# New instruction orders for the first five tiles of an attention and gate kernel on eight cores

### What is the reference?

```python
xn = _layernorm(x, axis=-1)
# s: attention in windows of 64 tokens
qkv = (xw @ W_qkv).reshape(B * nw, WINDOW, 3, NUM_HEADS, HEAD_DIM)
q = _layernorm(q, ln_gamma, ln_beta)
k = _layernorm(k, ln_gamma, ln_beta)
attn = softmax(einsum('bqhd,bkhd->bhqk', q * SCALE, k))
out = einsum('bhqk,bkhd->bqhd', attn, v).reshape(B * nw, WINDOW, C)
s = out @ W_proj + b_proj
# g: the gate
g = _silu(einsum('bsi,oi->bso', xn, sign(weight)))
x = x + s * g
```

### Which lines change?

The five lists get new orders, mainly for tiles 0 to 7 and for 13 to 15; tiles 9 to 12 keep theirs but for single places. In the DMA list (`SP_ORDER`) x of tile 0 goes ahead of the first gate piece, and `stq.13`, a piece of k, is the first q or k piece, among the gate's pieces. In POOL's list the v loads stand between the subtractions, the second one at the place of `dv1.15`. On ScalarE two signs precede `lnx.0`. One wait is added, for a stage buffer that shares its memory with kT; the heads of the lists are shown, up to the first places of q and v.

```diff
 PE_ORDER = """
-xnT.0 f0_0.0 xnT.1 f0_1.0 xnT.2 f0_0.1 xnT.3 f0_1.1 f0_0.2 f0_1.2 f0_2.2 f0_2.1 f0_3.2 f0_0.3 f0_1.3 f0_2.0 f0_3.0
-f0_3.1 f0_2.3 f1_0.1 f0_3.3 f1_0.2 f1_1.2 f1_0.3 f1_1.3 f1_1.1 f1_2.1 xnT.4 f1_2.3 f1_0.0 f1_1.0 f1_3.1 f1_2.0 f1_2.2
-f1_3.2 f0.4 f1_3.3 f1_3.0 f1.4 q0.3 q0.0 q0.2 q0.1 q1.3 q1.0 q1.1 q1.2 qT.0 qT.3 q1.4 q0.4 k1.0 k1.2 qT.1 v0.1 k0.0
-k0.2 k1.1 v0.4 kT.0 k0.4 kT.2 sc.0 k1.3 v1.0 qT.2 qT.4 k0.1 k1.4 sc.2 v1.1 kT.1 v0.0 k0.3 sc.1 kT.4 xnT.5 v0.2 v1.2
+xnT.0 f0_0.0 f0_1.0 xnT.1 xnT.2 f0_0.1 xnT.3 f0_0.2 f1_0.2 f0_1.2 f0_1.1 f0_2.0 f0_3.0 f0_2.1 f0_3.1 f0_2.2 f0_3.2
+f1_0.1 f1_0.0 f0_0.3 f1_1.1 f1_2.1 f1_1.2 xnT.4 f0_1.3 f1_1.0 f1_3.1 f1_2.2 f1_3.2 f1_2.0 f1_3.0 f1.4 f1_0.3 f0_2.3
+f1_1.3 f1_2.3 f1_3.3 f0_3.3 f0.4 q0.3 q0.4 q0.1 q0.0 q1.3 q1.0 q1.1 q0.2 qT.3 q1.2 v0.1 qT.1 q1.4 qT.0 k1.3 k1.2 qT.2
+k1.0 qT.4 k0.0 k0.2 v1.0 k0.4 kT.0 v0.4 sc.0 kT.2 xnT.5 k0.1 v0.0 sc.2 k1.1 q1.5 k0.3 v1.2 kT.1 av.0 q0.5 kT.3 sc.1
...
 ACT_ORDER = """
-sg.0 lnx.0 rsx.0 xnTe.0 lnx.1 lnx.2 rsx.1 rsx.2 sg.4 lnx.3 rsx.3 sg.1 lnx.4 rsx.4 xnTe.1 sg.5 xnTe.2 sg.2 xnTe.3 sg.3
+sg.0 sg.1 lnx.0 rsx.0 xnTe.0 lnx.1 lnx.2 rsx.1 rsx.2 sg.3 sg.4 lnx.3 xnTe.1 rsx.3 sg.6 xnTe.2 xnTe.3 sg.2 lnx.4 rsx.4
...
 DVE_ORDER = """
-bn.0 agg.0 bn.1 xn.0 bn.2 agg.1 agg.2 bn.3 xn.2 agg.3 bn.4 xn.1 agg.4 wr.0 xn.3 xn.4 wr.1 wr.4 wr.3 wr.6 wr.2 wr.13
+bn.0 agg.0 bn.1 xn.0 bn.2 agg.1 agg.2 bn.3 xn.1 xn.2 agg.3 xn.3 wr.13 bn.4 agg.4 wr.4 xn.4 wr.0 wr.3 wr.6 wr.1 wr.2
...
 POOL_ORDER = """
-gs.0 wm.0 ws.0 wm.1 ws.1 wm.4 ws.4 wm.3 ws.3 wm.6 ws.6 wm.2 ws.2 wm.13 ws.13 wm.5 ws.5 wm.7 ws.7 dv0.15 wm.11 ws.11
-wm.8 ws.8 wm.15 ws.15 wm.12 ws.12 wm.14 ws.14 wm.10 ws.10 dp1.10 dv1.103 wm.9 ws.9 dp0.9 gm1.0 ga1.0 gm0.0 ga0.0 gm1.1
+gs.0 wm.13 ws.13 wm.4 ws.4 wm.0 ws.0 wm.3 ws.3 wm.6 ws.6 wm.1 ws.1 wm.2 ws.2 dv0.10 wm.7 ws.7 wm.5 ws.5 dv1.15 wm.14
+ws.14 wm.10 ws.10 wm.8 ws.8 wm.9 ws.9 wm.15 ws.15 wm.12 ws.12 dp1.12 dp0.12 wm.11 ws.11 gm1.0 ga1.0 gm0.0 ga0.0 gm1.1
...
 SP_ORDER = """
-stf.0 x.0 x.1 x.2 stf.4 x.3 x.4 stf.1 stq.0 stf.5 stf.2 stf.3 stq.1 stq.4 stf.6 stq.3 stf.7 stq.6 stq.2 stq.13 stq.7
-stq.5 stq.11 stq.8 stq.14 x.5 stq.15 stq.12 stq.10 stq.9 c.1 dP.0 dv.1 dv.0 dP.1 dP.2 da.0 dv.2 dP.3 da.1 dq.5 y.0
+x.0 stf.0 x.1 stf.1 x.2 x.3 stf.3 stf.4 stf.6 stq.13 x.4 stf.2 stq.4 stq.0 stf.5 stq.3 stf.7 stq.6 stq.1 stq.2 stq.7
+stq.9 stq.5 stq.10 stq.14 stq.8 stq.15 stq.12 c.1 stq.11 x.5 dP.0 dv.0 dP.2 da.0 dq.5 dP.1 dv.1 dv.2 dP.3 da.1 y.0
...
                     back = R if h == 'q' else RK
                     if t >= back:
                         sync.wait_ge(done_t, CT[('sc', t - back)])
+                    if h == 'k':
+                        wait_unstaged(sync, 'kT', t)
```

More of the change, by code:

```diff
@@ L41 @@
 PE_ORDER = """
-xnT.0 f0_0.0 xnT.1 f0_1.0 xnT.2 f0_0.1 xnT.3 f0_1.1 f0_0.2 f0_1.2 f0_2.2 f0_2.1 f0_3.2 f0_0.3 f0_1.3 f0_2.0 f0_3.0
-f0_3.1 f0_2.3 f1_0.1 f0_3.3 f1_0.2 f1_1.2 f1_0.3 f1_1.3 f1_1.1 f1_2.1 xnT.4 f1_2.3 f1_0.0 f1_1.0 f1_3.1 f1_2.0 f1_2.2
-f1_3.2 f0.4 f1_3.3 f1_3.0 f1.4 q0.3 q0.0 q0.2 q0.1 q1.3 q1.0 q1.1 q1.2 qT.0 qT.3 q1.4 q0.4 k1.0 k1.2 qT.1 v0.1 k0.0
-k0.2 k1.1 v0.4 kT.0 k0.4 kT.2 sc.0 k1.3 v1.0 qT.2 qT.4 k0.1 k1.4 sc.2 v1.1 kT.1 v0.0 k0.3 sc.1 kT.4 xnT.5 v0.2 v1.2
-kT.3 av.0 q0.5 sc.3 k1.5 q1.5 p1.0 av.1 p0.0 f1.5 f0.5 av.2 k0.5 v0.5 sc.4 p1.1 p0.1 v1.4 v0.3 p1.2 sc.5 v1.5 p0.2
@@ L47 @@
-v1.3 f0.6 q1.6 av.4 v1.6 av.3 q0.6 k0.6 p0.4 k1.6 p1.3 k1.7 v0.6 p1.4 f1.6 sc.6 p0.3 q1.7 k0.7 q0.7 v0.7 av.6 v1.7
-f1.7 av.5 f0.7 p1.6 p0.6 q0.8 p1.5 p0.5 q1.8 sc.7 k0.8 k1.8 v0.8 v1.8 av.7 f0.8 f1.8 q0.9 q1.9 sc.8 k0.9 k1.9 p0.7
+xnT.0 f0_0.0 f0_1.0 xnT.1 xnT.2 f0_0.1 xnT.3 f0_0.2 f1_0.2 f0_1.2 f0_1.1 f0_2.0 f0_3.0 f0_2.1 f0_3.1 f0_2.2 f0_3.2
+f1_0.1 f1_0.0 f0_0.3 f1_1.1 f1_2.1 f1_1.2 xnT.4 f0_1.3 f1_1.0 f1_3.1 f1_2.2 f1_3.2 f1_2.0 f1_3.0 f1.4 f1_0.3 f0_2.3
+f1_1.3 f1_2.3 f1_3.3 f0_3.3 f0.4 q0.3 q0.4 q0.1 q0.0 q1.3 q1.0 q1.1 q0.2 qT.3 q1.2 v0.1 qT.1 q1.4 qT.0 k1.3 k1.2 qT.2
@@ L49 @@
+k1.0 qT.4 k0.0 k0.2 v1.0 k0.4 kT.0 v0.4 sc.0 kT.2 xnT.5 k0.1 v0.0 sc.2 k1.1 q1.5 k0.3 v1.2 kT.1 av.0 q0.5 kT.3 sc.1
+v1.1 k1.5 p1.0 sc.3 v0.2 p0.0 v0.5 av.1 f1.5 f0.5 av.2 k0.5 p1.1 k1.4 v1.4 p0.1 v1.5 p0.2 sc.5 kT.4 v0.3 v1.3 sc.4
+p1.2 f1.6 f0.6 k1.6 av.4 v0.6 av.3 q0.6 k0.6 q1.6 q0.7 k0.7 q1.7 v1.7 p0.4 v0.7 sc.6 f1.7 f0.7 p1.3 v1.6 av.5 p0.3
+k1.7 p1.4 av.6 q0.8 p0.5 p1.5 q1.8 p1.6 p0.6 sc.7 k0.8 k1.8 v0.8 v1.8 av.7 f0.8 f1.8 q0.9 q1.9 sc.8 k0.9 k1.9 p0.7
 p1.7 v0.9 av.8 v1.9 f0.9 f1.9 q0.10 q1.10 sc.9 k0.10 k1.10 p0.8 p1.8 v0.10 av.9 v1.10 f0.10 f1.10 q0.11 q1.11 sc.10
@@ L50 @@
 k0.11 k1.11 p0.9 p1.9 v0.11 av.10 v1.11 f0.11 f1.11 q0.12 q1.12 sc.11 k0.12 k1.12 p0.10 p1.10 v0.12 av.11 v1.12 f0.12
-f1.12 q0.13 q1.13 sc.12 k0.13 v1.13 k1.13 k0.14 k1.14 v0.13 av.12 f1.13 q1.14 v0.14 sc.13 f0.13 q0.14 p0.11 k0.15
-q0.15 k1.15 v1.15 q1.15 sc.14 v1.14 v0.15 p0.12 f0.14 av.13 p1.11 av.14 p1.12 sc.15 f1.14 p0.13 p0.14 PT.15 p1.14
-av.15 p1.13 f1.15 aT.15 f0.15 p3.15 p0.15 p2.15
+f1.12 q0.13 q1.13 sc.12 k0.13 k1.13 v0.13 k1.14 k0.14 v1.13 f1.13 f0.13 sc.13 q1.14 p1.11 v0.14 av.12 q0.14 p0.11
@@ L54 @@
+k0.15 q1.15 q0.15 v1.14 sc.14 v1.15 k1.15 av.13 p0.12 p1.12 av.14 v0.15 p1.13 f0.14 sc.15 p0.14 p0.13 p1.14 PT.15
+f1.14 av.15 f1.15 aT.15 f0.15 p3.15 p0.15 p2.15
 """
 ACT_ORDER = """
-sg.0 lnx.0 rsx.0 xnTe.0 lnx.1 lnx.2 rsx.1 rsx.2 sg.4 lnx.3 rsx.3 sg.1 lnx.4 rsx.4 xnTe.1 sg.5 xnTe.2 sg.2 xnTe.3 sg.3
-si0.2 si0.0 si0.1 sg.6 si0.3 sg.7 xnTe.4 si1.1 si1.2 si0.4 si1.3 si1.0 si1.4 sq0.3 sq0.0 lq0.3 sq0.2 eq0.3 lq0.0 eq0.0
-sq0.1 lq0.2 eq0.2 lq0.1 sq1.3 eq0.1 sq1.0 lq1.0 sq1.1 eq1.0 lq1.3 eq1.3 lq1.1 sq1.2 eq1.1 lq1.2 eq1.2 sq1.4 lq1.4
@@ L61 @@
[L61 to L65, removed]
@@ L66 @@
-sk1.6 lk1.6 ek1.6 sk1.7 lk1.7 vE0.6 ek1.7 si1.6 ex0.6 ex1.6 sq1.7 lnx.8 rsx.8 sk0.7 lq1.7 eq1.7 sq0.7 lk0.7 ek0.7
-lq0.7 vE0.7 eq0.7 vE1.7 si1.7 si0.7 sq0.8 lq0.8 eq0.8 lnx.9 rsx.9 sq1.8 ex0.7 ex1.7 lq1.8 sk0.8 eq1.8 sk1.8 lk0.8
-ek0.8 lk1.8 vE0.8 ek1.8 vE1.8 si0.8 si1.8 lnx.10 sq0.9 rsx.10 sq1.9 lq0.9 eq0.9 ex0.8 lq1.9 eq1.9 sk0.9 ex1.8 sk1.9
+sg.0 sg.1 lnx.0 rsx.0 xnTe.0 lnx.1 lnx.2 rsx.1 rsx.2 sg.3 sg.4 lnx.3 xnTe.1 rsx.3 sg.6 xnTe.2 xnTe.3 sg.2 lnx.4 rsx.4
+si0.0 si0.2 si0.1 sg.5 sg.7 xnTe.4 si1.1 si1.2 si1.0 si1.4 si1.3 si0.3 si0.4 sq0.3 lq0.3 sq0.4 eq0.3 sq0.1 lq0.4 eq0.4
@@ new lines @@
+sq0.0 lq0.1 eq0.1 lq0.0 sq1.3 eq0.0 sq1.0 lq1.3 eq1.3 lq1.0 sq1.1 eq1.0 sq0.2 lq1.1 eq1.1 sq1.2 lq0.2 eq0.2 vE0.1
+lq1.2 eq1.2 sq1.4 lq1.4 sk1.3 eq1.4 sk1.2 lk1.3 ek1.3 lk1.2 ek1.2 sk1.0 lk1.0 sk0.0 ek1.0 sk0.2 lk0.0 ek0.0 lk0.2
+vE1.0 ek0.2 lnx.5 rsx.5 sk0.4 kTe.0 lk0.4 ek0.4 vE0.4 kTe.2 ex1.0 ex0.0 sk0.1 lk0.1 xnTe.5 ek0.1 vE0.0 sk1.1 ex0.2
+ex1.2 lk1.1 sq1.5 ek1.1 lq1.5 sk0.3 eq1.5 lk0.3 vE1.2 ek0.3 kTe.1 sq0.5 kTe.3 lq0.5 eq0.5 ex0.1 ex1.1 vE1.1 sk1.5
+lk1.5 ek1.5 ex1.3 vE0.2 ex0.3 vE0.5 si1.5 si0.5 sk0.5 lk0.5 ek0.5 sk1.4 lk1.4 vE1.4 ek1.4 vE1.5 lnx.6 rsx.6 kTe.4
@@ L69 @@
+ex0.5 ex1.5 vE0.3 vE1.3 ex0.4 ex1.4 si1.6 si0.6 lnx.7 sk1.6 rsx.7 vE0.6 lk1.6 ek1.6 sq0.6 lq0.6 sk0.6 eq0.6 lk0.6
+sq1.6 ek0.6 lq1.6 sq0.7 eq1.6 lq0.7 sk0.7 eq0.7 lk0.7 sq1.7 ek0.7 vE1.7 lq1.7 eq1.7 vE0.7 ex1.6 ex0.6 lnx.8 si1.7
+si0.7 rsx.8 vE1.6 sk1.7 lk1.7 ek1.7 sq0.8 lq0.8 eq0.8 sq1.8 lq1.8 eq1.8 ex0.7 ex1.7 sk0.8 sk1.8 lk0.8 lnx.9 ek0.8
+rsx.9 vE0.8 lk1.8 ek1.8 vE1.8 si0.8 si1.8 lnx.10 sq0.9 rsx.10 sq1.9 lq0.9 eq0.9 ex0.8 lq1.9 eq1.9 sk0.9 ex1.8 sk1.9
 lk0.9 ek0.9 lk1.9 ek1.9 vE0.9 vE1.9 si0.9 si1.9 lnx.11 sq0.10 rsx.11 sq1.10 lq0.10 eq0.10 ex0.9 lq1.10 eq1.10 sk0.10
@@ L72 @@
 lq0.12 eq0.12 ex0.11 lq1.12 eq1.12 sk0.12 ex1.11 sk1.12 lk0.12 ek0.12 lk1.12 ek1.12 vE0.12 vE1.12 si0.12 si1.12 lnx.14
[L73 to L76, removed]
+sq0.13 rsx.14 sq1.13 lq0.13 eq0.13 lq1.13 sk0.13 eq1.13 ex0.12 lk0.13 sk1.13 ek0.13 ex1.12 lk1.13 vE0.13 ek1.13 sk1.14
@@ L77 @@
+sk0.14 lk1.14 ek1.14 vE1.13 lk0.14 ek0.14 si1.13 si0.13 lnx.15 ex1.13 rsx.15 sq1.14 ex0.13 lq1.14 eq1.14 vE0.14 sq0.14
+lq0.14 eq0.14 sk0.15 lk0.15 sq1.15 ek0.15 lq1.15 sq0.15 eq1.15 vE1.14 lq0.15 eq0.15 ex0.14 ex1.14 vE1.15 sk1.15 lk1.15
+ek1.15 vE0.15 si0.14 ex0.15 ex1.15 PTe.15 si1.14 si1.15 aTe.15 si0.15
 """
 DVE_ORDER = """
-bn.0 agg.0 bn.1 xn.0 bn.2 agg.1 agg.2 bn.3 xn.2 agg.3 bn.4 xn.1 agg.4 wr.0 xn.3 xn.4 wr.1 wr.4 wr.3 wr.6 wr.2 wr.13
-wr.7 wr.5 wr.11 rq0.3 wr.8 rq0.0 wr.14 mq0.3 mq0.0 rq0.2 rq0.1 wr.15 mq0.2 rq1.3 mq0.1 rq1.0 wr.12 rq1.1 mq1.0 mq1.3
@@ L83 @@
[L83 to L97, removed]
@@ L98 @@
-sb0.11 sm1.13 mq0.14 rcp.13 rk0.15 rq0.15 mk0.15 qTe.14 mq0.15 rk1.15 mk1.15 mx0.14 rq1.15 mx1.14 sm0.14 sm1.14 mq1.15
-kTv.15 sb0.12 rcp.14 aE0.13 aE1.13 qTe.15 aE1.14 aE0.14 sb1.11 sb1.12 mx0.15 mx1.15 sm0.15 sm1.15 sb0.13 rcp.15 sb0.14
-sb1.14 aE0.15 aE1.15 sb1.13 bg1.15 bx1.15 pg3.15 bg0.15 ga3.15 bx0.15 pg0.15 ga0.15 pg2.15 ga2.15
+bn.0 agg.0 bn.1 xn.0 bn.2 agg.1 agg.2 bn.3 xn.1 xn.2 agg.3 xn.3 wr.13 bn.4 agg.4 wr.4 xn.4 wr.0 wr.3 wr.6 wr.1 wr.2
+wr.7 wr.9 wr.5 wr.10 rq0.3 wr.14 rq0.4 mq0.3 rq0.1 mq0.4 rq0.0 mq0.1 wr.8 rq1.3 mq0.0 rq1.0 mq1.3 wr.15 mq1.0 rq1.1
@@ new lines @@
```

(44 more changed lines are left out.)

### What does the profiler show before the change?

The page is one execution under the profiler, slowest core; times in us unless marked ns, Lnnn a source line. Parts: engine busy times, 40 slices in busy tenths (PEclk is TensorE's granted clock), DMA queues, the critical chain, the costliest instruction groups (busy, mean ns, idle before and its releaser), DMA issues.

```text
span 341.5 us, 7898 instructions; the slowest of 8 cores (331.9 to 341.5 us)
## 1 busy us (share of the span) xinstructions
PE 304.1 (89%) x2417; PEld 143.2 (42%) x2456; DVE 237.9 (70%) x387; ACT 191.7 (56%) x370; POOL 107.7 (32%) x101
## 2 busy tenths in 40 slices
PE   0269989996999989999989999999999999999994
PEld 0143434443454434444434444444444444444452
DVE  0684589975568676578846969494948779657756
ACT  1477655556387444634733683756557485955530
POOL 0035699910000533324307303132230500022591
PEclk9999999999899999999999999999999999999999
DMA  5999999299316668395695696574765535735624
GB/s 156 325 333 341 344 313 163 76 163 171 56 33 110 83 192 176 118 207 63 186 150 177 154 195 131 130 156 118 136 146 126 116 106 100 95 65 108 115 88 185
DMA packets 77577, 52.99 MB, mean 155 GB/s; under 512 B 67424, under 2 KB 69728, under 8 KB 77024
## 3 DMA queue, kind: packets, MB, share of 16 engines
q1 hardware_dynamic: 76528, 48.25, 58.8%
q0 software_dynamic: 576, 4.19, 7.6%
q10 hardware_dynamic: 432, 0.04, 0.1%
HBM read 29.92 MB, written 8.39 MB: 112 GB/s over the span
## 4 chain that ended last, share of the span: by engine, by line
PE 52%; DMA 17%; DVE 12%; issue 7%; POOL 3%; ACT 3%; SPq 3%; DVEq 0%; ACTq 0%; POOLq 0%
PE P_A L746 49%; DMA s_bf<-wqk 8%; DMA wqkv_sb<-wv 5%; DVE wmean_sb L508 2%; DMA at_sb<-a_sb 2%; DVE qkn L445 2%; DVE sumsq L434 2%; PE P_C L771 2%; PE P_C L802 1%; DMA kT_sb<-qkn 1%; SPq L313 1%; POOL wqkv_sb L392 1%; DVE negM L471 1%; POOL s_bf L401 1%; DMA PT_sb<-E_sb 1%
## 5 line engine op out<-in xcount | busy, mean ns | idle before, releaser
L746 PE MATMUL P_A<-wqkv_sb,xnT 128*128 128x512 bf16 x742 | 171.4, 382 | 8.5 <-DMA wqkv_sb<-wv 2.9
L746 PEld LDWEIGHTS P_A<-wqkv_sb,xnT 128*128 128x128 bf16 x768 | 73.0, 98 | 93.2 <-issue 10.4
L401 POOL TENSOR_TENSOR s_bf<-s_bf,g_sb 128x512 bf16<-128x512 bf16 x30 | 35.0, 1170 | 191.7 <-DVE s_bf L502 177.0
L434 DVE TENSOR_REDUCE sumsq<-sq_sb 128x8 f32<-128x512 f32 x64 | 43.3, 678 | 32.1 <-ACT sq_sb L590 32.0
L746 PE MATMUL P_A<-wfs_sb,xnT 128*128 128x512 bf16 x249 | 59.9, 387 | 2.7 <-ACT xnT L583 1.2
L746 PE MATMUL P_A<-wproj_sb,at_sb 128*128 128x512 bf16 (+1 forms) x258 | 58.6, 372 | 2.2 <-ACT g_sb L616 0.9
L590 ACT ACTIVATE sq_sb<-P_A 128x512 f32<-128x512 f32 x64 | 37.9, 591 | 30.7 <-PE P_A L746 24.6
L445 DVE TENSOR_TENSOR qkn<-P_A,rstd 128x512 bf16<-128x512 f32 x64 | 43.5, 683 | 8.8 <-PE P_T L755 4.8
L746 PEld LDWEIGHTS P_A<-wproj_sb,at_sb 128*128 128x128 bf16 x264 | 24.9, 98 | 31.1 <-issue 4.2
L609 ACT CAST v_sb<-P_A 128x512 bf16<-128x512 f32 x32 | 18.5, 581 | 34.1 <-PE P_A L746 34.1
L746 PEld LDWEIGHTS P_A<-wfs_sb,xnT 128*128 128x128 bf16 x256 | 24.5, 99 | 31.2 <-issue 4.6
(11 more groups left out here) (63 smaller groups left out, 218.6 us busy)
## 6 DMA issues: line engine op xcount, KB each, us to landing
x_sb<-x SPq DMA_DIRECT2D x16, 512.0 KB, 4.7
y<-x_sb SPq DMA_DIRECT2D x15, 512.0 KB, 2.9
wqkv_sb<-wv POOLq DMA_DIRECT2D x2, 1024.0 KB, 14.0
wproj_sb<-wproj POOLq DMA_DIRECT2D x2, 1024.0 KB, 14.9
v_sb<-v_sb SPq DMA_DIRECT2D x32, 64.0 KB, 2.0
stage<-wffnT SPq DMA_DIRECT2D x3, 512.0 KB, 11.2
s_bf<-wqk SPq DMA_DIRECT2D x3, 512.0 KB, 12.0
stage<-wqk SPq DMA_DIRECT2D x3, 512.0 KB, 11.3
```

Of the source, the lines that this page charges most:

```text
L401: ins = gpsimd.tensor_tensor(out=s_bf[t % 2][:, c], in0=s_bf[t % 2][:, c], in1=g_sb[t % NG][:, c], op=ALU.mult)
L434: return vector.tensor_reduce(out=sumsq[t % RS][:, i * 8:(i + 1) * 8], in_=sq_sb[slot_sq[(g, t)]][:, :].rearrange("p (h d) -> p h d", d=64 ...
L746: ins = tensor.matmul(out=P_A[bank_a[(n, t)]][:, 0:hi - lo], lhsT=src[:, k * 128:(k + 1) * 128], rhs=w[:, k * 512 + lo:k * 512 + hi], star ...
```

### How fast was the old version?

| what | before |
|---|---|
| median of 3 runs | 344.15 us (342.34 to 345.1) |
| profiled execution | 343.04 us, its slowest core's span 341.5 us |
| spans of the eight cores | 331.9 to 341.5 us |
| TensorE (PE) busy | 304.1 us, 89% |
| VectorE (DVE) busy | 237.9 us, 70% |
| ScalarE (ACT) busy | 191.7 us, 56% |
| POOL busy | 107.7 us, 32% |
| PE busy in 0 to 25, 25 to 50, 50 to 75, 75 to 100 us | 6.32, 23.68, 23.71, 21.59 us |
| bytes moved per time in those stretches | 271, 333, 141, 99 GB/s |

### What was predicted before the run?

TensorE was taken to bound the kernel almost everywhere (304.1 of 341.5 us busy). Start 0.5 plus v 4.6 minus q 2.1 gave 3.0 us gained, about 2 kept: 342.0 us predicted, range 338.0 to 346.5.

### What happened to the run time?

The edit cost 0.61% of the run time.

Over 20 runs the changed kernel took 345.09 us (342.66 to 346.98), the kernel before 343.59 us in 20 runs of its own; the ratio is 1.0061, 95% interval 1.0041 to 1.0082. So the change costs 0.6%, some 2 us, where a gain of about 2 us was forecast. The medians count every execution; the ratios leave out the few slow ones, in which the cores of a die ran at a lower granted clock or the time was over 1.5% above the fastest of that kernel.

A forecast was written before the change was run, and what follows sets the result against it.

The forecast's parts named there:

- The v weights: Second v load issued near 51 us: 2.94 us wait and 1.7 us cold clock go, about 4.6 us gained.
- the ways to the other side: Clock drop at first q product (1.7 us), q/k pieces about 2 us late, middle loses 2 us: about 347 us.
- The clock: Behind the v wait, eight v matmuls took 3.57 us where seven took 1.67: a cold clock, 1.7 us.
- The q weights: Seven POOL subtractions instead of six before the first q product, moving it from 43.60 to about 45.7 us: 2.1 lost.
- The start: Before 25 us: x of tile 0 1.6 us earlier, its logarithm later at about 14.5 us; 0 to 1 us gained.
- The middle tiles: Their reordering can give either sign, so about 2 us of the 3.0 us gain was kept.

### Why was the prediction wrong?

The main cause of the outcome: the second v load, moved early, took DMA time from the last k weight pieces, which TensorE needs sooner than that half of v. The last-but-one piece of the q and k weights landed 23.99 us after its issue. VectorE, which works through its list in order, stood 6.28 us at that piece's sum with the q norms behind it, and TensorE waited 5.45 us for those and then ran its matmuls at half speed. With the second v load issued only after that piece had landed, and all else of the change kept, the piece landed after 16.29 us, the wait fell to 0.29 us, and the kernel took 338.8 us instead of 345.1 (beside 343.5 and 343.6 us of the kernel before). With the two v loads alone moved early in the kernel before, it took 352.3 us.

That the DMA engines had no room at 50 us could be read from the kernel before, in stretches of 5 us on its slowest core (the last two columns are the DMA share and GB/s):

```profile
50.00:55.00 5.00, 4.48 (x21) 1.82 (x20) 4.71 (x8) 2.97 (x10) 4.54 (x6) 1.00 0.84 182
55.00:60.00 5.00, 4.34 (x32) 2.25 (x31) 5.00 (x9) 3.16 (x10) 4.54 (x5) 1.00 0.96 175
60.00:65.00 5.00, 4.95 (x25) 2.27 (x24) 5.00 (x7) 2.11 (x6) 4.54 (x5) 1.00 0.27 101
```

Point by point:

- *The v weights: issued near 51 us instead of 65.92, the second v load lands well before it is needed, and about 4.6 us are gained.* This step failed. The first half is right: the load was issued at 50.41 us and no core waits for v any more. But the sum took an early load to be free. The profile of the kernel before had the answer: the DMA engines were busy at 84 and 96% up to 60 us and fell to 27% only then. The fall from 333 to 141 GB/s at 50 us was no sign of room, since the engines stayed busy while they wrote fewer bytes. The last pieces were in the queue then, and each v load takes some 5.5 to 7 us of all 16 engines (30% and 39% of 18 us). The price stood among the ways to the other side as a delay of "2 us or so" and was not in the sum. It is 7.7 us at the piece (23.99 less 16.29), and 5.45 us of wait plus 1.7 us of slow matmuls at TensorE.
- *The gain is on the slowest core, the price on all.* Before, two of eight cores waited for v; after, VectorE waits for the k piece on all eight, and TensorE for the q norms behind it. Over the runs the median core's span went from 337.5 us (kernel before) to 340.8 us, while the slowest, which sets the time, went up by about 2 us. As an estimate from the two profiled slowest cores, 4.6 us of one wait and its slow matmuls were swapped for 7.1 us of another.
- *The clock: 1.7 us of slow matmuls behind the v wait.* These were read rightly, and they came back in another place. Eight matmuls took 3.57 us behind the new wait and sixteen took 3.62 us a little later. Between 65 and 85 us the mean granted clock fell below 1.00, to 0.83 to 0.91, on the five cores whose wait for the q norms was 4.1 us or more and on none of the others, whose waits were 3.1 us or less. The length of the wait alone does not settle it: in the kernel before, slow matmuls followed the v wait of 2.94 us on one core and none followed that of 3.23 us on another. The Trainium skill, "TensorE: Matmul & The Clock Gate", section "What's actually happening", gives two levels, 1.2 and 2.4 GHz, the lower being what an idle engine falls to. The 446 and 226 ns a matmul here, about two to one, agree with that.
- *The q weights: a seventh subtraction ahead of the first q product, 2.1 us lost.* The product moved nearly as said, to 45.48 us on the same core 6 (said: 45.7, before: 43.60). But with only the heads of the five lists, up to the first q product, taken from the change, the time did not change (ratio 1.0005, 0.9968 to 1.0043), so a loss of 2.1 us did not reach the end. That head holds the change of the start as well.
- *The start: x first, but two signs ahead of its logarithm, 0 to 1 us gained.* The step from one transfer to the next was sized with 333 GB/s, the rate of 25 to 50 us; the first stretch had 271. On the same core 6, x came 5.4 us earlier rather than 1.6 and the logarithm of tile 0 started at 13.38 us (said: 14.5). Nothing was gained: in the first 25 us PE is busy for 6.32 us before and 6.30 us after on that core, 7.1 and 6.7 us in the mean of the eight.
- *The middle tiles, either sign.* With the second v load late, the change is worth 4.7 us against before (338.8 and 343.5 us). How much of that is the v wait and how much the later orders stays open: the run that was to take the v wait alone out of the kernel before, by issuing the second v load ahead of a proj load, took 339.0 us, but on a chip where the kernel before took 340.7 us (ratio 0.9964, 0.9926 to 1.0001).
- *The range and the way to the other side.* That the measured 345.1 us lies inside the stated 338.0 to 346.5 us is luck and owed to the width of the range, since the term that was to bring the gain failed. Of the three losses named for the other side (about 347 us), one came, the delayed k pieces, and larger. The 63 matmuls from the first q product on took 14.12 us, so no slow clock stood there, and with the second v load late the rest of the change showed no loss.
